# Moving the weights' turn and the first max rows in the prologue of a fused attention and channel-mix kernel

## The edit

The three weight transposes leave their place ahead of the first max unit; they are done behind the eighth max unit, into a bank of the ring instead of `max_ps`, and ScalarE's two copies to `w_T` follow its work on the second batch. The prologue waits for these copies ahead of unit 21 and no longer ahead of unit 0. The first turn of the maxima is done ahead of unit 18 instead of unit 20. On SyncE the wait for the copied max rows and their two transfers come ahead of the load of stack 1 and of the stores of the second batch's parts, instead of behind them.

```diff
@@ SyncE
                 sp.dma_start(columns[:, 2 + c:3 + c], w.rearrange("(c o) -> c o", o=1)).then_inc(columns_landed[1], 16)
+            sp.wait_ge(ring_drained, 1)
+            store_max_rows(0, 0)
+
             sp.wait_ge(parts_stored[0], 6 * 16)
             sp.wait_ge(pool_rows_set, 2 * BUF - 1)
             load_stack(1, 1)
@@
                 sp.wait_ge(pool_low_set, i + 1)
                 store_part(1, which, 1)
-
-            sp.wait_ge(ring_drained, 1)
-            store_max_rows(0, 0)
             sp.wait_ge(parts_stored[1], 6 * 16)
@@ TensorE
-            pe.wait_ge(w_landed, 3 * 16)
-            for i in range(3):
-                tr = nc.tensor.transpose(max_ps[:, 1, 1, i * P:(i + 1) * P], w_sb[:, i, :], ident[:, :])
-            tr.then_inc(w_turned, 1)
@@
-            pe.wait_ge(w_scaled, 2)
             pe.wait_ge(dve_rows_set, 1)
             pe.wait_ge(pool_rows_set, 1)
             for e in range(UNITS * LEAD):
                 if e < GH:
                     pe.wait_ge(head_landed[MAX_ORDER[e]], 2 * PARTS * 16)
-                if e == UNITS * (LEAD - 1):
+                if e == 2 * GH:
+                    pe.wait_ge(high_set, FIRST)
+                    pe.wait_ge(low_set, FIRST)
+                    pe.wait_ge(w_landed, 3 * 16)
+                    for i in range(3):
+                        tr = nc.tensor.transpose(ring_ps[:, 1, i * P:(i + 1) * P], w_sb[:, i, :], ident[:, :])
+                    tr.then_inc(w_turned, 1)
+                if e == GUNITS // 2 + 2:
                     pe.wait_ge(max_split, SPLITS)
+                    turn_max(0, 0)
+                if e == UNITS * LEAD - 1:
                     pe.wait_ge(high_set, FIRST + 2)
-                    pe.wait_ge(low_set, FIRST)
                     pe.wait_ge(whole_set, 2)
-                    turn_max(0, 0)
+                    pe.wait_ge(w_scaled, 2)
@@ ScalarE
-            act.wait_ge(w_turned, 1)
-            nc.scalar.activation(w_T[:, 0:2, :].rearrange("p i c -> p (i c)"), max_ps[:, 1, 1, 0:2 * P], ACT.Identity)\
-                .then_inc(w_scaled, 1)
-            nc.scalar.activation(w_T[:, 2, :], max_ps[:, 1, 1, 2 * P:3 * P], ACT.Identity, scale=0.5).then_inc(w_scaled, 1)
             act.wait_ge(x_turned, 2 * B)
             for which in (1, 0):
                 high_part(1, which)
                 nc.scalar.activation(qk_whole[:, which, :], turned_x(1), ACT.Identity,
                                      scale=columns[:, which:which + 1]).then_inc(whole_set, 1)
+            act.wait_ge(w_turned, 1)
+            nc.scalar.activation(w_T[:, 0:2, :].rearrange("p i c -> p (i c)"), ring_ps[:, 1, 0:2 * P], ACT.Identity)\
+                .then_inc(w_scaled, 1)
+            nc.scalar.activation(w_T[:, 2, :], ring_ps[:, 1, 2 * P:3 * P], ACT.Identity, scale=0.5).then_inc(w_scaled, 1)
```

## The program it belongs to

```python
q = x * rotation_params; k = x * entangle_params; v = x      # per head, D = 8
w = softmax(einsum('bhid,bhjd->bhij', q, k) / sqrt(8))
x = layernorm(x + einsum('bhij,bhjd->bhid', w, v))
xr = mu_r * x + (1 - mu_r) * x_prev                          # x_prev: x one token earlier
xk = mu_k * x + (1 - mu_k) * x_prev
ffn = sigmoid(xr @ W_r.T) * (square(relu(xk @ W_k.T)) @ W_v.T)
x = layernorm(x + ffn)
```

## Baseline

| what | value |
|---|---|
| time, median of 3 runs | 443.48 us (443.38 to 444.04) |
| the profiled execution | 442.26 us, span 440.4 us |
| PE, DVE, ACT, POOL busy | 91%, 80%, 68%, 10% of the span |
| three weight transposes, L397 | 0.85 us, at 9.12 |
| max units in the prologue, L404 | two every 2.53 us (PE pairs start at 37.26 and 39.79) |
| last queries' transfer of group 0 issued by ScalarE, L646 | to 16.27 |
| last maximum of the prologue, L774 | a pair from 43.73, 2.36 us |

### Its profile

The page is one execution under the profiler, slowest core; times in us unless marked ns, Lnnn a source line. Parts: engine busy times, 40 slices in busy tenths (PEclk is TensorE's granted clock), DMA queues, the critical chain, the costliest instruction groups (busy, mean ns, idle before and its releaser), DMA issues.

```text
span 440.4 us, 7395 instructions
## 1 busy us (share of the span) xinstructions
PE 400.5 (91%) x2237; PEld 158.8 (36%) x2237; DVE 350.3 (80%) x414; ACT 297.5 (68%) x580; POOL 42.8 (10%) x88
## 2 busy tenths in 40 slices
PE   4399299999999999999969999999999999999954
PEld 3144133333333333333323333333333333454423
DVE  4399388889888989888857898889898887756666
ACT  3400177878788888888857887888888787556561
POOL 9510000000000000000000000000000000022321
PEclk9999999999999999999979999999999999999996
DMA  4467120002001100110021000100000000000020
GB/s 125 87 207 228 49 70 19 1 15 70 17 0 29 63 11 1 35 62 5 0 60 45 4 0 25 62 15 1 1 2 3 0 4 0 3 0 1 0 72 25
DMA packets 9790, 15.64 MB, mean 36 GB/s; under 512 B 1497, under 2 KB 6489, under 8 KB 9305
## 3 DMA queue, kind: packets, MB, share of 16 engines
q1 hardware_dynamic: 9272, 14.88, 11.3%
q10 hardware_dynamic: 480, 0.26, 0.3%
HBM read 8.59 MB, written 5.24 MB: 31 GB/s over the span
## 4 chain that ended last, share of the span: by engine, by line
PE 84%; DVE 6%; DMA 3%; ACT 2%; issue 2%; ACTq 2%; POOL 0%; POOLq 0%; SPq 0%; DVEq 0%
PE max_ps L404 32%; PE ring_ps L433 29%; PE ring_ps L422 17%; DVE neg_max L774 3%; PE max_ps L452 2%; DMA q_stack<-max_turned 2%; ACTq L646 2%; ACT probs L728 1%; PE ring_ps L413 1%; PE max_ps L493 1%; PE max_ps L484 1%; DMA x_sb<-in_L_attn_inputs_dram 1%; PE max_ps L476 1%; PE ring_ps L476 0%; DVE qk_parts L862 0%
## 5 line engine op out<-in xcount | busy, mean ns | idle before, releaser
L774 DVE TENSOR_REDUCE neg_max<-max_ps 128x1 f32<-128x1024 f32 x256 | 301.6, 1220 | 59.6 <-PE max_ps L404 59.6
L728 ACT ACTIVATE probs<-ring_ps 128x512 f32<-128x512 f32 x512 | 268.6, 603 | 85.3 <-PE ring_ps L422 83.6
L422 PE MATMUL ring_ps<-q_stack,k_stack 64*128 64x512 f32 x512 | 206.5, 471 | 0.5
L404 PE MATMUL max_ps<-k_stack,q_stack 62*128 62x512 f32 x512 | 175.6, 464 | 21.4 <-DMA q_stack<-max_turned 7.8
L433 PE MATMUL ring_ps<-probs,v_aug 128*32 128x512 f32 x1024 | 137.9, 611 | 0.0
L404 PEld LDWEIGHTS max_ps<-k_stack,q_stack 62*128 62x128 f32 x512 | 82.5, 199 | 149.7 <-DVE neg_max L774 121.3
L422 PEld LDWEIGHTS ring_ps<-q_stack,k_stack 64*128 64x128 f32 x512 | 85.9, 187 | 54.3 <-ACT probs L728 47.2
L997 POOL TENSOR_TENSOR max_high<-neg_max,no_max 128x16 bf16<-128x16 f32 x16 | 3.5, 222 | 334.6 <-DVE neg_max L774 334.6
L433 PEld LDWEIGHTS ring_ps<-probs,v_aug 128*32 128x32 f32 x1024 | 20.2, 108 | 32.1 <-ACT probs L728 14.0
L674 ACT ACTIVATE max_turned<-ring_ps 32x128 fp32r<-32x128 f32 x16 | 4.3, 267 | 28.6 <-PE ring_ps L413 28.6
L1036 POOL TENSOR_TENSOR rstd<-var_eps,minus_half 128x4 f32<-128x4 f32 (+1 forms) x10 | 9.0, 899 | 41.5 <-DVE var_eps L831 41.5
(11 more groups left out here) (68 smaller groups left out, 124.3 us busy)
## 6 DMA issues: line engine op xcount, KB each, us to landing
k_stack<-k_parts SPq DMA_DIRECT2D x28, 128.0 KB
q_stack<-q_parts SPq DMA_DIRECT2D x28, 128.0 KB
k_parts<-qk_parts SPq DMA_DIRECT2D x4, 512.0 KB, 4.4
q_parts<-qk_parts SPq DMA_DIRECT2D x8, 256.0 KB, 4.8
x_sb<-in_L_attn_inputs_dram SPq DMA_DIRECT2D x4, 256.0 KB, 4.1
out_dram<-o_sb SPq DMA_DIRECT2D x3, 256.0 KB, 2.3
k_stack<-qk_parts SPq DMA_DIRECT2D x8, 64.0 KB
q_stack<-max_turned SPq DMA_DIRECT2D x32, 8.0 KB
```

The lines of the kernel that those rows point to most:

```text
L404: mm = nc.tensor.matmul(max_ps[:, e % 2, half, :], q_stack[first:first + MAX_ROW, buf, tile // HS2, h % 2, tile % HS2 * P:(tile % HS2 + 1) ...
L422: nc.tensor.matmul(ring_ps[:, slot(fill_rank(0, u, last)), :], k_stack[at:at + ALL_ROWS, j % BUF, h % 2, tile * P:(tile + 1) * P].bitcast( ...
L728: nc.scalar.activation(probs[:, s % 2, SCORE_ORDER[h], :], ring_ps[:, slot(fill_rank(0, u, last)), :], ACT.Exp, scale=SCALE).then_inc(ring ...
L774: nc.vector.tensor_reduce(neg_max[:, tile // (NT // 2), column:column + 1], max_ps[:, e % 2, :, :].rearrange("p k t -> p (k t)"), AX.X, AL ...
```

## A guess before measuring

The prediction took group 0 to be bound by max rows waiting in SyncE's queue: step 8's later second rows swallow the whole early gain. Sum: 443.5 + 5.5 (step 8) + 1 (slow restart) = 450.0 us, range 443.0 to 453.0.

## Measured

The edit cost 1.5% of the run time.

The changed kernel takes 449.98 us (449.10 to 450.53) against 443.43 us for the kernel before (442.55 to 444.04): 1.0146 times as long, 95% interval 1.0125 to 1.0168. It is slower by 6.5 us; the prediction was 450.0 us.

The account below looks back on a forecast made before the run.

Parts of the forecast that it names:

- The gain in the prologue: Ahead of group 0: first max rows sent by 40.2, landing by 42.5, group 0 starting near 43, 9.5 us earlier.
- the wait ahead of step 0: At the start of group 0: it cannot begin until the first max rows land, expected by 42.5 us.
- the landing of the heads: In the prologue: the fourth head's queries, issued to 16.27, land near 18.5, so unit 3 gains about 2.3 us.
- The three transposes: In the prologue, behind unit 8: they give back 0.7 us of the units' gain.
- The shift of the queue: In SyncE's queue: load of stack 1 at about 40.2, 10.3 us later; load of stack 2 near 63.1, not 52.73.
- The tail: Behind the load of stack 2: transfers end near 80.5, second max rows land near 80.8, step 8 loses 5.5 us.
- The strongest counter-case: At step 8: second rows use other engines, land near 74.4, step 8 0.9 us earlier, 442.6 us; chance of faster 0.20.
- The slow restart: On TensorE after the long idle at step 8: restarting slowly costs about 1 us.

## Looking back

### Why the prediction was right

**The main cause.** The kernel became 6.5 us slower because the second max rows of group 0 now land at 81.5 us, and step 8 starts at 81.55 instead of 75.29. Sending the first rows early moved everything behind them in SyncE's queue by 10 to 11 us: the load of stack 1 from 29.86 to 41.12, and the load of stack 2, which has to wait for the stores, from 52.73 to 63.09. The second rows stand behind that load, and land when its transfers have ended. With the second rows sent ahead of the load of stack 2 the same kernel took 434.3 us, 1.9% less than the kernel before and 15.7 us less than the changed one; with the first rows sent late again, and the rest of the change kept, it took 443.1 us against 443.07, no difference. So the change has one effective part, the early sending; it does bring 8.2 us at step 0 (52.48 to 44.32), and the wait it creates eight steps later, 14.2 us, takes back more.

**The gain in the prologue was over-estimated.** The prediction had the first rows land by 42.5 and group 0 start near 43, 9.5 us earlier; it started at 44.32. The step that failed is the wait ahead of step 0: the prediction took the rows for the last thing that it waits for. The rows had moved by 42, but step 0 begins with a max unit, and this waited for VectorE's maximum of unit 20, done at 44.19. A smaller error is the landing of the heads. The prediction looked at the fourth head alone and gave unit 3 a gain of 2.3 us; but the transfers of the third head landed only near 18.1, so unit 2 started at 18.16, and units 4 and 5, which follow from VectorE's maxima of units 2 and 3, from 20.70 in place of 22.06, a gain of 1.4 us. The three transposes then gave back 0.7 us, as predicted (26.4 in place of 27.12 for unit 8). So the rows were sent by 41.0 and not by 40.2. Of all this only the last 0.8 us bears on the sum, since step 8 waits for something else.

**The shift of the queue was right by two errors that cancel.** The load of stack 1 was expected from 40.2 and began at 41.12; the stretch from it to the load of stack 2 was taken over as 22.87 us and measured 21.97. The load of stack 2 thus began at 63.09, where 63.1 was predicted: luck, for both errors were 0.9 us.

**The tail behaved as read.** The prediction took from the kernel before that a load alone keeps a few DMA engines busy for 17.4 us, and that an 8 KB transfer behind it lands only when they are free: 80.8 us. It landed at 81.5, with step 8 6.3 us late where 5.5 was predicted. With half of the bytes in that one load, and SyncE's loop written out for it, step 8 came at 73.51 and the time was 442.75 us; of the 8.0 us at step 8 about 5.5 belong to the bytes and the rest to the loop and an earlier start. So the load's bytes on these few engines are most of the wait. The strongest counter-case, that the rows use other engines than those still busy, would have given 442.6 us, and is refuted: the rows landed 10.1 us after their first transfer was issued, when the load's last packet had ended at 80.64.

**Why the tail is so long, which the prediction did not know.** A query transfer of a load takes 16 rows from DRAM into 32 partitions, two copies in one transfer whose outermost dimension is the copy. Through the tail the DMA share was 0.13 of sixteen engines, that is about two. The trace's packet records say the same: from 72 to 80 two packets run at a time (for 0.4 us of the 8 a third), and the rows' packets run one at a time from 80.39, where a query packet ends, and two at a time from 80.64, where the last query packet ends. The records name no engine, but these times are those of rows that take over each of the tail's two engines as it comes free. With each query transfer, in every load, cut into two plain ones of 16 rows, at the same bytes and in the same order, the rows' wait fell from 10.9 to 3.5 us after their issue and the kernel took 439.81 us. The Trainium skill, on its page DMA: Bandwidth & Descriptors (Why a DMA increments its semaphore by 16 and not by 1), gives the number of engines of a transfer as the largest number up to 16 that divides the slowest dimensions of both its sides; with a leading dimension of 2 that makes two engines for the query transfers, and also two for the rows, which are written to two partitions. The trace agrees, with its share of 0.13 and its two packets at a time.

**The slow restart was right in size.** About 1 us was put down to TensorE after the long idle, with no row for its size. The granted clock fell to 0.50 (the 1.2 GHz level) during the wait of 14.24 us, and the three steps from step 8 took 9.28 us (81.55 to 90.83) against 8.09 before (75.29 to 83.38), 1.2 us more. Together with the 6.3 us at step 8 that is 7.5 us; the spans differ by 6.9 and the medians by 6.5, so some 0.6 to 0.9 us came back later, and where was not traced. The forecast had 5.5 + 1 = 6.5 us in place of these 7.5: the mechanism was right, but that 450.0 met 449.98 so closely is luck.

### What to carry to other kernels

When a transfer is moved ahead in an engine's issue order, follow everything behind it to its own deadline: here the first rows let step 0 start 8 us earlier, but the next ones of their kind, issued at almost the same time as before (70.63 against 70.35), landed 10 us after that, behind a load that had begun 10 us later. Here a DMA share that stayed at 0.13 was a tail on two engines, and 8 KB transfers sent behind it waited for its end. Send the small transfer with a deadline ahead of the bulk load whose data is needed much later (434.3 us here), or cut the bulk load so that it uses more engines (439.81 us).

### What the runs showed of the hardware

A queue of its own did not free the first rows from the tail: issued by ScalarE they still took 6.14 us, against 8.82 us in SyncE's queue, while SyncE's transfers went on to 52.06. From 47.19 to 49.46 their packets ran in turn with those of SyncE's transfers.

In the kernel with the spread load TensorE was idle for only 2.77 us before step 8, yet after it had resumed work the granted clock was 0.66 and then 0.50 in the stretches from 70 to 74, and the two steps from 69.48 took 7.98 us where the kernel before took 5.42 (75.29 to 80.71). In the kernel before, on the other hand, the granted clock is recorded as 1.00 around 52.48, but the first score matmuls there took 0.79 us, as long as those of the changed kernel at 81.55 under a granted clock of 0.50. And in the kernel with half of the load the clock is recorded as 0.50 from 28 to 52, while four matmuls of two max units took 2.35 us there as in the kernel before under 1.00. In these stretches a matmul's duration says more than the recorded clock.
